# A decoder kernel whose 32x32 band inverses are taken in two 16-row blocks at once, with the corner made by TensorE

## The edit

The inverse of a 32x32 band is taken as two 16x16 diagonal blocks, both in one operation (the tile `x` has a gap so that the second block lies at an even stride), in 14 columns instead of 30. The lower left corner is cleared first (`apart`). ScalarE copies the corner of the original band (`corner`); TensorE multiplies it with the block inverses (`low`), ScalarE keeps the result (`keep_c`), TensorE forms the corner of the inverse and its transpose (`both`), and VectorE adds them to the two tiles (`fill`). `first` and `lay` now wait for `fill`. The four MERGE strings are new for all stages.

```diff
-GATES, COLUMNS = 24, range(1, 31)
+GATES, COLUMNS = 24, range(1, 15)
...
-    "inverse": {"vector": " ".join(f"spread.{h} diagonal.{h} " + " ".join(f"product.{h}.{k} update.{h}.{k}" for k in COLUMNS)
-                                   + f" turned.{h}" + ("" if h else " zeros") + f" placed.{h}" for h in HALVES)},
+    "inverse": {"vector": " ".join(f"spread.{h} apart.{h} diagonal.{h} " + " ".join(f"product.{h}.{k} update.{h}.{k}" for k in COLUMNS)
+                                   + f" turned.{h}" + ("" if h else " half_rows zeros") + f" placed.{h}" for h in HALVES)},
...
+    D_.corner, D_.upper_half = keep("delta_corner", [128, B * 8, 32]), keep("delta_upper_half", [128, 1])
+    D_.x, D_.prod = late("x", [128, 2 * 528]), late("prod", [128, 112])
...
+        def low(h):
+            def step(b):
+                pe.wait_ge(*st.done("vector", "p.1", b))
+                pe.wait_ge(*st.done("scalar", "keep_hT.0" if h else "silu_z.1", b))
+                pe.wait_ge(*st.done("scalar", f"corner.{h}", b))
+                pe.wait_ge(*inverse.done("vector", "zeros"))
+                pe.wait_ge(*inverse.done("vector", f"turned.{h}"))
+                for i in range(8):
+                    for q in range(4):
+                        rows = slice(32 * q, 32 * q + 32)
+                        mm = nc.tensor.matmul(T.ps[b][rows, 32 * i:32 * i + 32], D_.corner[rows, 8 * b + i, :], D_.xc[rows, 8 * b + i, :],
+                                              start=True, stop=True)
+                mm.then_inc(st.tensor[b], 1)
+            return step
+
+        def both(h):
+            def step(b):
+                pe.wait_ge(*inverse.done("vector", f"placed.{h}"))
+                pe.wait_ge(*st.done("scalar", f"keep_c.{h}", b))
+                if h:
+                    pe.wait_ge(*st.done("vector", "add_x.0", b))
+                else:
+                    pe.wait_ge(*st.done("scalar", "silu_v.1", b))
+                for i in range(8):
+                    for q in range(4):
+                        rows = slice(32 * q, 32 * q + 32)
+                        nc.tensor.matmul(T.ps[b][rows, 256 + 32 * i:288 + 32 * i], D_.xr[rows, 8 * b + i, :], D_.qh[rows, 8 * b + i, :],
+                                         start=True, stop=True)
+                for i in range(8):
+                    for q in range(4):
+                        rows = slice(32 * q, 32 * q + 32)
+                        mm = nc.tensor.matmul(T.ps[b][rows, 512 + 32 * i:544 + 32 * i], D_.qh[rows, 8 * b + i, :], D_.xr[rows, 8 * b + i, :],
+                                              start=True, stop=True)
+                mm.then_inc(st.tensor[b], 1)
+            return step
...
-                pe.wait_ge(*st.done("vector", "p.1", b))
-                pe.wait_ge(*st.done("scalar", "keep_hT.0" if h else "silu_z.1", b))
-                pe.wait_ge(*inverse.done("vector", f"turned.{h}"))
+                pe.wait_ge(*st.done("vector", f"fill.{h}", b))
...
+        def corner(h):
+            def step(b):
+                act.wait_ge(*inverse.done("vector", "half_rows"))
+                act.wait_ge(*st.done("scalar", f"gather.{h}", b))
+                if h:
+                    act.wait_ge(*st.done("tensor", "low.0", b))
+                nc.scalar.activation(head(D_.corner, b)[:, :, 16:32], head(D_.bands, b)[:, :, 16:32], ACT.Copy,
+                                     scale=D_.upper_half[:, 0:1]).then_inc(st.scalar[b], 1)
+            return step
+
+        def keep_c(h):
+            def step(b):
+                act.wait_ge(*st.done("tensor", f"low.{h}", b))
+                nc.scalar.activation(head(D_.qh, b), T.ps[b][:, 0:256].rearrange("p (i n) -> p i n", n=32), ACT.Copy).then_inc(st.scalar[b], 1)
+            return step
...
         def lay(h):
             def step(b):
-                act.wait_ge(*inverse.done("vector", f"placed.{h}"))
+                act.wait_ge(*st.done("vector", f"fill.{h}", b))
...
+        def fill(h):
+            def step(b):
+                dve.wait_ge(*st.done("tensor", f"both.{h}", b))
+                for tile, at, columns in ((D_.xc, 256, slice(0, 16)), (D_.xr, 512, slice(16, 32))):
+                    mm = nc.vector.tensor_tensor(head(tile, b)[:, :, columns], head(tile, b)[:, :, columns],
+                                                 T.ps[b][:, at:at + 256].rearrange("p (i n) -> p i n", n=32)[:, :, columns], ALU.add)
+                mm.then_inc(st.vector[b], 1)
+            return step
...
+        def apart(h):
+            def step():
+                dve.wait_ge(*st.done("vector", f"spread.{h}"))
+                nc.vector.memset(x[:, 16:32, 0:16], 0.0).then_inc(st.vector[0], 1)
+            return step
...
+        blocks = D_.x[:, :].rearrange("p (e r) -> p e r", e=2)[:, :, 0:512].rearrange("p e (t s) -> p e t s", s=32)
 
         def product(h, k):
-            rows, columns = 31 - k, k
+            rows, columns = 15 - k, k
 
             def step():
                 dve.wait_ge(*st.done("vector", f"update.{h}.{k - 1}" if k > 1 else f"diagonal.{h}"))
-                nc.vector.tensor_tensor(D_.prod[:, 0:rows * columns].rearrange("p (t s) -> p t s", s=columns),
-                                        x[:, k + 1:32, k:k + 1].to_broadcast([128, rows, columns]),
-                                        x[:, k:k + 1, 0:k].to_broadcast([128, rows, columns]), ALU.mult).then_inc(st.vector[0], 1)
+                nc.vector.tensor_tensor(D_.prod[:, 0:2 * rows * columns].rearrange("p (e t s) -> p e t s", e=2, s=columns),
+                                        blocks[:, :, k + 1:16, k:k + 1].to_broadcast([128, 2, rows, columns]),
+                                        blocks[:, :, k:k + 1, 0:k].to_broadcast([128, 2, rows, columns]), ALU.mult).then_inc(st.vector[0], 1)
             return step
```

More of the change, by code:

```diff
@@ L84 @@
     "tensor": (
-        "20130203102312302031031210031223132032131013003220312002103323130130223011210013232010000333331021023001133122"
-        "1221221322c02111002313210cccc23131201012c323c0cc21303210033032323203120121301231001221103020303220130121301230"
-        "2131231020130303020323201321023020302130210131231323010231303302310210012021331312212112111223102"),
+        "00123023102103023003210320123102312313211210232310131032001011330322032031302013231020001021320333003301122332"
+        "231121212220110310232c101cccc3231212010213c3ccc103202130033232030232301213120123130210231021031332122030030103"
@@ L88 @@
+        "21120301201302132012312010031303020323023101123202031021030123212032132031201010032103202330313312212311221131"
+        "112"),
     "scalar": (
-        "0200213323s11ss00sssss2230s203301111302231321www030330211220031303032231032021112100312300033310321211w1222210"
-        "c00231321gc0ccc23c1cc1c320102c312c30ccc2ccc3102300333013322300222011123110310212031200033021322130112013231023"
-        "1002330120023003323201213231121033312001300132122111221"),
+        "0002312231301sss002ss0sw0332213s032s11s132w130212211033201w310001031133032203322021031230001231230332121211200"
@@ L92 @@
+        "3201cw321cgc3ccc023121ccc20103c213ccccccc033022113201030323300223330012212132021103112301230132120033130001320"
+        "22120113021302130102330100220330131022322132113201100002133332322111211"),
     "vector": (
-        "001223w2103012331000213002233223103w12031w1132wwww010w223311ww3222233300003300121323110w0w22w0113www1120031003"
-        "22331130122313330000023100000002333331330111232200132030311011212132222220210000111323300213032133303320222221"
-        "2121112311211211gggcggcccggggggggccggggggggggcgccccc0011ccc223ccciiciiiiiiiiiiiiiiiiii3iiiiccciiiiiiiiiiiciiii"
@@ L96 @@
-        "ciiiiiiiiiiii00332iiiiiiiiiiiii21iiiiiiiiii1iiiiiiiiii3iiiiiiiiiiiiiiiii0ii2ii3iiii0ii0i0i1iii32ii3iiiiiii22ii"
-        "i1i01123013020013332002002100133303313300222220203310121303223010221113000020113231130333133332210000033030211"
-        "22203221121113132000113331120113221110122111223232023122120"),
+        "000101221332331w2000231002203302w32311320w01w13ww20w1w122w30300001123232320311w11223w131ww2023213ww0131w110033"
+        "00223301122300000133323003000033011131222213332000310122233031112212320010133011333222230333331000020120223212"
@@ L99 @@
+        "2212121211112111gggcgggcgcccgggggggggggggcccggggcccc00211cc323iciiiiiciciiiiciiiiciciciciiciiiiiiiiiciiiii0033"
+        "2112iii3iiii0iiiiiiii2iiiiiiiiiiiii13iiii2i033322210i003111300221103200033312200002000133333130102322020323210"
+        "12131103212300223110201002011302321120022333320011232323200003001111331211033111001112223312222330023223331311"
+        "211121"),
     "gpsimd": (
-        "201330230211ww03ww213000033312ww111222032101230102233103210033221100330223112103302121"),
+        "013200321231ww03120300031233122112ww3ww02120130211303203213322001100330223112100233211"),
@@ L813, in delta_buffers @@
     D_.bands, D_.xr = keep("delta_bands", [128, B * 8, 32]), keep("delta_xr", [128, B * 8, 32])
```

(47 more changed lines are left out.)

## What the kernel has to compute

```python
def step(Sst, inp):
    q_t, k_t, v_t, g_t, b_t = inp
    Sst = Sst * jnp.exp(g_t)[..., None, None]
    kv = jnp.einsum('bhkv,bhk->bhv', Sst, k_t)
    delta = (v_t - kv) * b_t[..., None]
    Sst = Sst + k_t[..., None] * delta[..., None, :]
    o = jnp.einsum('bhkv,bhk->bhv', Sst, q_t)
    return (Sst, o)
```

## Baseline

| | before |
|---|---|
| time, median of 3 runs | 370.14 us (369.82 to 371.59) |
| the profiled execution | 367.73 us, span of its slowest core 365.9 us |
| PE busy | 312.0 us (85%), 2829 instructions |
| DVE busy | 265.4 us (73%), 689 instructions |
| ACT busy | 191.8 us (52%), 421 instructions |
| POOL busy | 115.3 us (32%), 108 instructions |
| chain that ended last | PE 50%, DVE 27%, ACT 9% |
| in that chain, L1360 and L1350 (update and product) | 5% and 4% |

### One profiled run, no edit

The page is one execution under the profiler, slowest core; times in us unless marked ns, Lnnn a source line. Parts: engine busy times, 40 slices in busy tenths (PEclk is TensorE's granted clock), DMA queues, the critical chain, the costliest instruction groups (busy, mean ns, idle before and its releaser), DMA issues.

```text
span 365.9 us, 7261 instructions; the slowest of 8 cores (357.9 to 365.9 us)
## 1 busy us (share of the span) xinstructions
PE 312.0 (85%) x2829; PEld 233.3 (64%) x2829; DVE 265.4 (73%) x689; ACT 191.8 (52%) x421; POOL 115.3 (32%) x108
## 2 busy tenths in 40 slices
PE   0887888799999989999077599989988989999994
PEld 0525765688888854444024245678878976689994
DVE  4599889865657676839999997999413389963746
ACT  1478574276535317478247279762793236555230
POOL 2000037784864110499302400008302260121400
PEclk9999999699999999999659699995895599999999
DMA  6345647320000000000010000000000000000001
GB/s 153 92 132 139 203 118 174 121 66 3 1 2 3 0 0 1 0 2 0 0 41 2 3 0 4 2 2 0 4 2 2 2 1 2 1 2 2 3 0 30
DMA packets 11118, 12.01 MB, mean 33 GB/s; under 512 B 3350, under 2 KB 8774, under 8 KB 11084
## 3 DMA queue, kind: packets, MB, share of 16 engines
q1 hardware_dynamic: 10364, 11.22, 11.3%
q10 hardware_dynamic: 720, 0.33, 0.3%
HBM read 11.27 MB, written 0.27 MB: 32 GB/s over the span
## 4 chain that ended last, share of the span: by engine, by line
PE 50%; DVE 27%; ACT 9%; DMA 4%; issue 4%; SPq 3%; POOL 2%; DVEq 0%; ACTq 0%
PE ps L599 7%; PE ps L875 5%; DVE delta_x L1360 5%; DVE delta_prod L1350 4%; PE ps L984 4%; PE ps L1578 4%; DMA quant_n<-in_L_ffn_shared_w 4%; DVE quantised_w L1714 3%; PE ps L1587 3%; SPq L156 3%; ACT delta_nb L1072 2%; DVE all_lanes L1156 2%; PE ps L886 1%; PE ps L898 1%; PE ps L224 1%
## 5 line engine op out<-in xcount | busy, mean ns | idle before, releaser
L200 POOL TENSOR_TENSOR rstd<-spread,minus_half 128x1 f32<-128x1 f32 x24 | 13.2, 557 | 104.7 <-DVE spread L193 104.7
L875 PE MATMUL ps<-delta_wv,delta_xT 128*128 128x512 f32 x64 | 31.4, 641 | 4.1 <-DVE all_lanes L1156 3.7
L1131 POOL TENSOR_TENSOR delta_norm<-delta_norm,minus_half 128x8 f32<-128x8 f32 x8 | 13.3, 1663 | 67.2 <-DVE delta_norm L1183 67.1
L1156 DVE TENSOR_TENSOR all_lanes<-ps,all_lanes 128x512 f32<-128x512 f32 x32 | 20.1, 682 | 7.2 <-POOL all_lanes L1124 7.0
L875 PEld LDWEIGHTS ps<-delta_wv,delta_xT 128*128 128x128 f32 x64 | 12.8, 205 | 19.7 <-issue 15.5
L984 PE MATMUL ps<-all_lanes 128*128 128x64 f32 x128 | 21.4, 338 | 2.4 <-ACT all_lanes L1089 2.4
L1360 DVE TENSOR_TENSOR delta_x<-delta_x,delta_prod 128x30 f32<-128x30 f32 (+14 forms) x60 | 21.4, 357 | 1.8
L1350 DVE TENSOR_TENSOR delta_prod<-delta_x 128x30 f32<-128x30 f32 (+14 forms) x60 | 21.4, 356 | 1.8
L984 PEld LDWEIGHTS ps<-all_lanes 128*128 128x128 f32 x128 | 20.6, 252 | 3.1 <-ACT all_lanes L1089 2.8
L1124 POOL TENSOR_TENSOR all_lanes<-all_lanes,delta_beta 128x1024 f32<-128x1024 f32 x8 | 15.3, 1923 | 23.0 <-ACT all_lanes L1043 23.0
L1116 POOL TENSOR_TENSOR all_lanes<-delta_upto,delta_gl 128x512 f32<-128x512 f32 x16 | 16.1, 1039 | 14.7 <-DVE delta_beta L1237 14.7
(11 more groups left out here) (302 smaller groups left out, 861.3 us busy)
## 6 DMA issues: line engine op xcount, KB each, us to landing
delta_wv<-in_L_attn_conv SPq DMA_DIRECT2D x4, 512.0 KB, 6.1
quant_n<-in_L_ffn_expert_w SPq DMA_DIRECT2D x1, 1024.0 KB, 6.6
early_context_wkv<-in_L_xattn_Wkv SPq DMA_DIRECT2D x1, 512.0 KB, 4.8
routed_w<-in_L_ffn_w1T SPq DMA_DIRECT2D x1, 512.0 KB, 4.6
routed_w<-in_L_ffn_w3T SPq DMA_DIRECT2D x1, 512.0 KB, 3.6
routed_w<-in_L_ffn_w2T SPq DMA_DIRECT2D x1, 512.0 KB, 4.4
early_delta_raw<-in_L_attn_WqkvT SPq DMA_DIRECT2D x2, 256.0 KB, 3.4
delta_wz<-in_L_attn_WzT SPq DMA_DIRECT2D x1, 512.0 KB, 3.6
```

The source lines that it names most:

```text
L875: mm = nc.tensor.matmul(bank(T, b, h), D_.xT[:, b, k:k + 128], D_.wv[:, k, 512 * h:512 * h + 512], start=(k == 0), stop=(k == 3))
L1156: mm = nc.vector.tensor_tensor(by_key_head(out[h][:, b, :, :])[:, :, r, :, :], product, by_key_head(D_.gd[h][:, b, :, :])[:, :, r, :, :], ...
```

## Timing with the edit

New time over old: 1.0735, so slower.

The kernel after takes 397.78 us (median), the kernel before in the same comparison 370.13 us: the ratio is 1.0735, with a 95% interval of 1.0708 to 1.0763. That is 27.6 us slower. (The after median counts one execution of 415.4 us in which one die was slower; the ratio leaves it out.)

A forecast was written before the change was run, and what follows sets the result against it. VectorE was taken to limit the first part, a nearly full TensorE from 206 us on. About 7 us earlier key products plus 2 to 3 us of gaps, against some 6 us of matmuls, gave 366 us, range 359 to 373.

The forecast's parts named there:

- the sum itself: Delta stage: key products about 7 us earlier, 2 to 3 us from gaps, against some 6 us new matmuls; net about 4 us less.
- The cost of the small matmuls: 768 more 32x32 matmuls on TensorE in the delta stage: 8 to 17 us, 10 likely.
- the stretch where TensorE is full: From 206 us on TensorE is nearly full, 11.93 of 12 and 11.66 of 12 us; some 6 us of new matmuls fall there.
- a row of 64 in 1.50 us: Profile row read as sixty-four matmuls on two tile positions in 1.50 us, 23 ns each.
- four tile positions at once: New 32x32 matmuls on TensorE: using four positions at once should be quicker than 23 ns each on two.
- The gain on VectorE: Inverse per half: 28 operations at about 7.0 us instead of 21.4, fills add about 2.4; saves about 12 us per half.
- The projections of half 1: Key products of half 1, waiting in VectorE's order behind the first inverse, come about 7 us earlier; kept, as TensorE idles there.
- 2 to 3 us more: Half 1: VectorE's gain of 12 us meets a full TensorE and gives back only the gaps, 2 to 3 us.
- The round trips: Each lane gets corner, keep, both, fill before first can start; ScalarE gets about 3 us per half.
- The other side: New matmuls cost 23 ns or more, nearly 18 us where TensorE is full, merge lengthens waits: about 375 us; slower 0.21.

The follow-up runs named there:

- the four experiments of the first set: Kernel after with wide fillers 385.0 us, thin corner 377.99, no round trips 400.73; kernel before in the new order 386.65; all beside before at 372.31.

## Review

### Why the prediction was wrong

It said 366 us, 4 us faster; measured were 397.78 us, 27.6 us slower (1.0735, 1.0708 to 1.0763).

**The main cause: TensorE's clock.** The step that failed first is the sum itself, which priced all work at the clock of before. In the kernel after, most cores run much of the solve part, where TensorE applies the inverses, at half clock. In one and the same execution the core with a mean granted clock of 0.936 took 367.2 us, and the seven with 0.855 to 0.871 took 391.4 to 396.6 us, 24 to 29 us more. The kernel before loses to the clock too: its slowest core took 365.9 us, and those at 0.95 took 359.3 and 359.4. So by these figures some 20 of the 27.6 us are clock that the change lost, and some 8 us (367.2 against 359.4) are there on the core that kept most of its clock. On the slow core the clock stood at 0.51 and 0.52 for 28 and 50 us, and its matmuls of 128x128 by 64 columns took 421 ns in the median, where the kernel before and the fast core took 275. With full-width matmuls added whose results nobody uses, the clock stayed at 0.94 to 0.96 and the kernel took 385.0 us instead of 397.78.

**What brought the clock down.** Two things that the change brings can do it, each alone. The new order of the engine programs, with the old inverse and no corner matmul, took 386.65 us against 372.31, at 0.86 to 0.87 on every core; with some full-width matmuls added, those of its cores that kept the clock took 360.9 to 363.5 us, so the loss there is clock. And 768 small matmuls put into the old order took 415.61 us against 370.05, at 0.87 to 0.91. Which move within the new order does it wasn't tried, nor was the block inverse in the old order; that stays open.

**The cost of the small matmuls.** The prediction priced 768 of them at 8 to 17 us, 10 likely, with 6 of these in the stretch where TensorE is full. This is the second step that failed. It took a row of 64 in 1.50 us for 64 matmuls; the profile has two records for each float32 matmul, so it was 32, and the change adds 1,532 records. And it took four tile positions at once for a saving. They do run fast, 9.4 ns a record, but in a run of them TensorE stops after every 128 records for 1.0 to 2.5 us with no engine as releaser, while instructions arrive in 16 KB packets. The kernel after spent 13.7 us in such gaps between 200 and 330 us, the kernel before 1.3, and 1.1 to 1.6 were left with an eighth of the corner matmuls. That the gaps are TensorE waiting for its instructions is read from these counts and not tested. With seven eighths of the corner matmuls left out, cores with a like clock (0.93) took 349.7 to 353.3 us instead of 367.2: 14 to 18 us for these.

**The gain on VectorE.** The operations were priced right: the 28 of a half were said to take 7.0 us and took 6.8, the fills 2.4 us, and took 2.3. What they were to give the kernel did not come. The projections of half 1 were said to start 7 us earlier as the first inverse gets shorter. They started at 197 us instead of 206, but 5.3 of these 9 us lie ahead of the inverse, which itself started earlier; from the start of the inverse to the projections it was 27.5 us instead of 31.2. The rest of the saving on VectorE was to give 2 to 3 us more. With the corner matmuls thinned to an eighth, a core took 121.6 us from the start of the first inverse to the last output product of the stage, at a granted clock of 0.86, and a core of the kernel before took 121.0 at 0.87. Neither the 7 us nor the 2 to 3 us show in it.

**What the sum left out.** It had no term for the stages ahead of the delta stage, though the order of all stages is new. The first inverse starts 5 us earlier on core 0 and 11 us earlier on core 1 of the kernel after, and as early with the old inverse in the new order. This is why the kernel with the thinned corner was some 10 us faster than before on its fastest cores. It hides part of what the change costs: with little of the clock lost (0.86 in that part against 0.90), the part from the first inverse to the end of the stage is 20.5 us longer (142.5 against 122.0), where the prediction had it 4 us shorter.

**The round trips.** The prediction named the way of each lane through corner copy, kept product, second product and fill as a cost. It was none that shows: with the kept copy and the fill left out the kernel took 400.73 us, no less.

**The other side.** The prediction gave 375 us to the case that the matmuls cost 23 ns or more each, all where TensorE is full, and that the new order lengthens the waits between lanes. The matmuls were there, at twice the number of records. The clock was not thought of, although the kernel before already ran two stretches at 0.57 and 0.53 (248 to 260 and 276 to 294 us).

### What to carry to other kernels

When a change makes TensorE's work smaller per instruction or reorders the programs of the engines, price the stretch at both clocks before summing, and look at the list of cores: cores of one program that differ by 25 us and by their granted clock tell the price at once. Count matmuls as records of the profile. Don't price many small ones by their time in a short run (9.4 ns a record): 1,536 records put into the old order cost 29.7 ns each, with gaps and the loss of clock in it. When a change comes with a new order of all steps, note where the changed part starts in both traces, or a gain from elsewhere will be put down to it: here the start moved by 5 to 11 us. The change took 29 us of work off VectorE (42.8 to 13.5) and put 39 us on a TensorE that was already busy for 85% of the span.

### What the runs showed of the hardware

A TensorE that is nearly always busy by the profile can stay at 1.2 GHz: 45 of 50 us busy at 0.52 and 27.75 of 28 at 0.51 with narrow and small work, where another core ran the same program at 0.98 to 1.00. Which of the two happens differs between cores and executions of one kernel, and the slowest core decides the time; the kernel before shows a little of it too (two sets of its runs spread from 363.0 to 374.4 us).

In the four experiments of the first set cores also stood at 0.81 in part of the dense stretch before the solve part, as in this stretch of the kernel with the thin corner, core 0:

```profile
204.00:208.00 4.00, 4.00 (x9) 1.78 (x8) 3.87 (x4) 3.90 (x8) 0.00 (x0) 0.81 0.00 0
```

The page "TensorE: Matmul & The Clock Gate" of the Trainium skill, Part 1, names a third state of 13/16 (1.95 GHz) once three cores of a die run dense matmuls. The row, with 0.81, agrees with that figure; the two kernels of the main comparison don't show it in this stretch (the kernel after stood at 1.00 from 204 to 208 us), so no part of the 27.6 us is put down to it.
